# Expert results weighed, guarded and added inside the expert stage, then scattered to the output

## The chip, the cores and the metric

The kernel runs on one core of a Trainium2 chip. The metric is device time in microseconds (us) of one execution. The core has five engines that run side by side: TensorE (PE in the profile: matmuls, PEld its weight loads), VectorE (DVE), ScalarE (ACT), GpSimd (POOL) and SyncE (SP, which here issues most transfers). Sixteen DMA engines move data between HBM and SBUF.

## The reference

The reference is one block of a graph network with 2,500 nodes of 256 features and 80,000 edges: graph attention and a lambda layer give a new residual x, and a layer of eight experts is added to it. The last part is what the change touches (one expert per token, places given out in order, 391 places an expert):

```
h = layernorm(x)
probs = softmax(h @ gate_w + gate_b); idx = argmax(probs); prb = probs[idx]
pos = place of the token in the queue of its expert; kept = pos < C          # C = 391
buf[idx, pos] = h                                                            # dropped where not kept
hmid = relu(buf @ w1 + b1); ybuf = hmid @ w2 + b2                            # 256 -> 1024 -> 256
y = ybuf[idx, min(pos, C - 1)] * (prb * kept)
y = nan_to_num(y, nan=0, posinf=1e4, neginf=-1e4)
out = x + y
```

## The kernel before

The program is a row of stages with a barrier between them: `prepare`, `plan`, `project`, `lambdas`, `attend` (the edges; most of the time), `node_update`, `experts`, `combine`. Each stage gives every engine its own list of instructions, and semaphores order them.

`prepare` loads x and the weights on SP's queue and then (line 270) writes zeros over the buffer `d_in` in HBM, 3,128 rows of 1,024 bytes, since an expert's empty places must read as zero. `plan` starts with a small read on the same queue, the last destination of each group of edges into `n_ends_i` (line 387); VectorE casts it (line 431), and the plan is made from it.

`node_update` works on 20 tiles of 128 nodes. It forms the residual in `m.x`, its layer norm in `norms` and the gate; from the gate come `place_all` (the row of `d_in` for each token: expert x 391 + place, or a row behind the last expert for a token without a place), `m.slot` (the row to read back) and `m.share` (gate weight, zero without a place). GpSimd then scatters `norms` to `d_in` by 20 indirect DMAs (line 1419). SP has loaded the weights of experts 0 and 1.

`experts` runs over eight experts, with two buffers for weights and for rows, q = e % 2. SP loads an expert's rows from `d_in` into `f_rows` in four parts (98, 98, 98 and 97 rows, line 1648), the weights of expert e once the results of expert e-2 are formed (semaphore `y`). TensorE takes for each expert, in this order: transposes of the rows (line 1666; ScalarE copies them to `rowst`), 32 widening matmuls (line 1674; ScalarE's relu to `hid`), 32 narrowing matmuls (line 1680; ScalarE adds the bias to `yt`), transposes of the results (line 1688). VectorE copies these from PSUM to `f_y` (line 1717), and SP stores them to `d_out` in HBM.

`combine` goes over the 20 tiles of nodes again. GpSimd reads each tile's rows back from `d_out` by an indirect DMA (line 1760), ScalarE multiplies them by `m.share` (line 1791), and VectorE works on pairs of tiles: three tests (not a number, above the largest float, below its negative; lines 1771 to 1773), three predicated copies of 0, 1e4 and -1e4 (line 1778), the sum with `m.x` (line 1781). SP stores the pair to the output.

Of the kernel before, what the change touches and what calls it, by code (L numbers as in the profile page):

```python
# [57 lines left out]
TRASH = EXPERTS * CAP  # L58
LN_EPS = 1e-5
# [44 lines left out]


def over_fours(eng, body, tail=0):


    for n in range(4):
        body(n, n)  # L110
    with eng.Fori(1, TILES // 4 - tail) as it:  # L111
        for r in range(4):
            body(it * 4 + r, r)
    for n in range(TILES - 4 * tail, TILES):
        body(n, n % 4)


def turns(n, r):

    return n // 4 if isinstance(n, int) else (n - r) // 4  # L120
# [40 lines left out]
def memory(nc, ctx):  # L161
# [21 lines left out]
    m.slot = sb("slot", [P, TILES], I32)  # L183
    m.share = sb("share", [P, TILES])
# [23 lines left out]
    m.d_in = dram("d_in", (TRASH + PAD, DIM))  # L208
    m.d_out = dram("d_out", (TRASH, DIM))
# [3 lines left out]
def front_memory(nc, ctx, m):  # L213

    def sb(name, shape, dt=F32):
        return ctx.enter_context(nc.sbuf_tensor(name, shape, dt))

    m.w_lr = sb("w_lr", [P, 2, 2, ROW])
    m.w_q = sb("w_q", [P, 2, DIM])
    m.w_k = sb("w_k", [P, 2, DIM])  # L220
    m.w_v = sb("w_v", [P, 2, DIM])
    m.bv = sb("b_v", [P, DIM])
    m.bk_row = sb("b_k_row", [1, DIM])
    m.cols = sb("lambda_cols", [P, 2, 4])
    m.zero = sb("zero", [P, 2048])
# [13 lines left out]
def prepare(nc, ctx, m, a):  # L239
# [10 lines left out]
    with nc.Block() as block:  # L250
        @block.sync
        def _(sp):
# [12 lines left out]

            total = TRASH * DIM
            m.zero_stored = 16 * -(-total // (P * 2048))
            for lo in range(0, total, P * 2048):
                n = min(P * 2048, total - lo) // 2048
                sp.dma_start(m.d_in.rearrange("r c -> (r c)")[lo:lo + n * 2048].rearrange("(p c) -> p c", c=2048),  # L270
                             m.zero[0:n, :]).then_inc(m.prepared, 16)
# [4 lines left out]
        def _(pool):  # L276
            pool.memset(m.x[:, TILES - 1, :], 0.0).then_inc(s["ones"], 1)
            pool.memset(m.zero[:, :], 0.0).then_inc(s["ones"], 1)
# [1054 lines left out]
def node_update(nc, ctx, m, a):  # L1333
# [5 lines left out]
    s = sem_set(nc, m.sems, "upd", "init row den share out neg_part low_e mixps hid stats1 aggr1 var1 rstd1 turned x1 stats2 aggr2 var2 rstd2 shift norm normps normt logits gex gexed oh posps gate_chain placed scattered")  # L1339
# [18 lines left out]
    norms = sb("u_norms", [P, TILES, DIM])  # L1358
# [32 lines left out]
    with nc.Block() as block:  # L1391
        @block.sync
        def _(sp):
            for e in range(2):
                load_expert(sp, m, a, e, e)

        @block.gpsimd
        def _(pool):
            pool.memset(neghalf[:, :], -0.5).then_inc(s["init"], 1)
            pool.memset(go_on[:, :, :], 1.0).then_inc(s["init"], 1)  # L1400
            pool.wait_ge(s["init"], 2)
# [9 lines left out]
            for b in range(FOURS + 1):  # L1411
                if b < FOURS:
                    roots(b, "var1", ve1, rs1, "rstd1")
                if b >= 1:
                    roots(b - 1, "var2", ve2, rs2, "rstd2")
            pool.wait_ge(s["placed"], 1)
# [7 lines left out]
        def _(act):  # L1424
# [9 lines left out]
            def normals(b):  # L1434
                act.wait_ge(s["shift"], b + 1)
                for n in range(4 * b, 4 * b + 4):
                    act.activation(norms[:, n, :], m.x[:, n, :], ACT.Identity, bias=shift[:, n:n + 1], scale=rs2[:, n:n + 1]).then_inc(s["norm"], 1)
# [14 lines left out]
        def _(dve):  # L1452
# [36 lines left out]
            def residual(b):  # L1489
# [8 lines left out]
                for i in range(4):  # L1498
                    n = 4 * b + i
                    dve.wait_ge(s["turned"], n + 1)  # L1500
                    dve.scalar_tensor_tensor(out=m.x[:, n, :], in0=hid[:, q, i, :], scalar=rs1[:, n:n + 1], in1=mix(n),
                                             op0=ALU.mult, op1=ALU.add).then_inc(s["x1"], 1)
                for i in range(4):
                    dve.wait_ge(s["x1"], 4 * b + i + 1)
                    dve.bn_stats(st[:, i, :], m.x[:, 4 * b + i, :]).then_inc(s["stats2"], 1)
# [25 lines left out]
            by_tile = lambda t: t.rearrange("p (n e) -> p n e", n=TILES)  # L1531
            ch.step(dve.tensor_scalar(trash[:, :], m.tile_ids[:, :, 0], float(TRASH), None, ALU.add))
# [81 lines left out]
def experts(nc, ctx, m, a):  # L1614

    sb = lambda name, shape, dt=F32: ctx.enter_context(nc.sbuf_tensor(name, shape, dt))
    s = sem_set(nc, m.sems, "exp", "rows* rowst rowsb up hid down y yt yb stored*")
    w1, w2, b1, b2 = m.w1, m.w2, m.b1, m.b2
    rows = sb("f_rows", [P, 2, 4, DIM])
    rowst = sb("f_rowst", [P, 2, CAP])  # L1620
    hid = sb("f_hid", [P, FCH, CAP])
    yt = sb("f_yt", [P, 2, CAP])
    y = sb("f_y", [P, 2, 4, DIM])
    WL = 16 * 4

    def over_experts(eng, body):
        body(0, 0, 0)
        body(1, 1, 0)
        with eng.Fori(1, EXPERTS // 2) as it:
            body(it * 2, 0, it)  # L1630
            body(it * 2 + 1, 1, it)

    with nc.Block() as block:  # L1633
        @block.sync
        def _(sp):
            def store(e, q):
                for j, n in enumerate(CTS):
                    sp.wait_ge(s["yb"], e * 4 + j + 1)
                    settle(sp, m)
                    sp.dma_start(m.d_out[bass.ds(e * CAP + j * CT, n), :], y[0:n, q, j, :]).then_inc(s["stored"][q], 16)  # L1640

            def expert(e, q, turn):
                if later(e):
                    sp.wait_ge(s["y"], (e - 1) * 2)
                    settle(sp, m)
                    load_expert(sp, m, a, e, q)
                for j, n in enumerate(CTS):
                    sp.dma_start(rows[0:n, q, j, :], m.d_in[bass.ds(e * CAP + j * CT, n), :]).then_inc(s["rows"][q], 16)
                if later(e):
                    store(e - 2, q)  # L1650
            over_experts(sp, expert)
            for e in (EXPERTS - 2, EXPERTS - 1):
                store(e, e % 2)
            for q in range(2):
                sp.wait_ge(s["stored"][q], 64 * (EXPERTS // 2))

        @block.tensor
        def _(pe):
            def expert(e, q, turn):
                pe.wait_ge(s["rows"][q], (turn + 1) * 64)  # L1660
                if later(e) or e >= 1:
                    pe.wait_ge(s["y"], e * 2)
                    pe.wait_ge(s["rowsb"], e * 2)
# [4 lines left out]
                pe.wait_ge(m.weights_in[q], (turn + 1) * WL)  # L1668
                pe.wait_ge(s["rowsb"], e * 2 + 2)
                for f in range(FCH):  # L1670
                    if not (isinstance(e, int) and e == 0 and f < 2):
                        pe.wait_ge(s["hid"], e * FCH + f - 1)
                    for half in range(2):
                        last = pe.matmul(m.bank[2 + f % 2][:, 0:CAP], w1[:, q, half, f * P:f * P + P], rowst[:, half, :],  # L1674
                                         start=(half == 0), stop=(half == 1))
                    last.then_inc(s["up"], 1)
                for out in range(2):
                    for f in range(FCH):
                        pe.wait_ge(s["hid"], e * FCH + f + 1)
                        last = pe.matmul(m.bank[4 + out][:, 0:CAP], w2[:, q, f, out * P:out * P + P], hid[:, f, :],  # L1680
                                         start=(f == 0), stop=(f == FCH - 1))
                    last.then_inc(s["down"], 1)
                pe.wait_ge(s["y"], e * 2 + 2)
                for j, n in enumerate(CTS):
                    if j % 2 == 0 and not (isinstance(e, int) and e == 0):
                        pe.wait_ge(s["yb"], e * 4)
                    for out in range(2):
                        last = pe.transpose(m.bank[6 + j // 2][0:n, (j % 2) * DIM + out * P:(j % 2) * DIM + out * P + P],  # L1688
                                            yt[:, out, j * CT:j * CT + n], m.ident[:, :])
                    last.then_inc(s["yt"], 1)  # L1690
            over_experts(pe, expert)

        @block.scalar
        def _(act):
            def expert(e, q, turn):
                for half in range(2):
                    act.wait_ge(s["rowst"], e * 2 + 1 + half)
                    act.copy(rowst[:, half, :], m.bank[half][:, 0:CAP]).then_inc(s["rowsb"], 1)  # L1698
# [159 lines left out]
```

## Time and profile before

| what | value |
| --- | --- |
| median of 3 runs | 1972.6 us (1970.83 to 1974.89) |
| the profiled execution | 1972.54 us |
| its span, first to last instruction | 1970.5 us |
| mean granted clock of TensorE | 0.837 |
| busy over the span: TensorE, VectorE, ScalarE, GpSimd | 68%, 53%, 44%, 40% |
| `node_update` from about 1559 us, first read of rows | 1694.48 us |
| first transpose of `experts` | 1702.56 us |
| start of `combine` | 1909.95 us |

Busy shares are means over the whole span, and `attend` makes up most of it; the stages after it are read in windows of their own. The granted clock has two levels, 1.00 (2.4 GHz) and 0.50 (1.2 GHz). A timeline row gives the start, the duration, the engine, the line, the operation and, in brackets, how long the engine sat idle before and what ended that; SPq rows are DMA issues on SP's queue.

### The profile page before, as it was taken

What the parts mean: (1) busy time and instruction counts of PE and PEld (TensorE: products, weight loads), DVE (VectorE), ACT (ScalarE), POOL (GpSimd) and SP (SyncE); (2) the same over time, 40 slices, a digit from 0 to 9 for tenths busy, and PEclk for the clock granted to TensorE, in tenths of its full rate; (3) what the DMA queues carried; (4) which work ended last, traced back from release to release, by engine and by line L of the source; (5) the groups of instructions that cost most, each with busy time, mean ns of one, the idle gap of its engine ahead of it and who ended that gap; (6) DMA issues with size and microseconds to landing.
All of it is one profiled execution on the core that took longest, in us unless ns stands there. A gap on an engine that the chain in (4) does not pass through costs nothing. (4 is left out here: it accounts for less than half of the span.)

```text
span 1970.5 us, 26266 instructions
## 1 busy us (share of the span) xinstructions
PE 1337.4 (68%) x6025; PEld 943.9 (48%) x6025; DVE 1048.7 (53%) x2208; ACT 869.5 (44%) x3346; POOL 795.3 (40%) x907
## 2 busy tenths in 40 slices
PE   2599514677776677667777777677767786499950
PEld 1476303455555455545555555455545455255530
DVE  3670205667676567676766667576657284000017
ACT  0241000556566466555655566555559522122211
POOL 3111372454654556555555555464550222200014
PEclk9998757887988879898888789888888775699985
DMA  4220243455655556555555556465551410144303
GB/s 156 79 95 7 68 114 96 124 141 136 158 140 144 136 137 155 146 149 141 145 144 146 146 145 159 132 155 138 141 144 55 133 29 21 49 119 118 118 27 95
DMA packets 161283, 230.62 MB, mean 117 GB/s; under 512 B 36421, under 2 KB 134078, under 8 KB 160766
## 3 DMA queue, kind: packets, MB, share of 16 engines
q1 hardware_dynamic: 121220, 124.33, 22.4%
q0 software_dynamic: 37056, 102.46, 20.5%
q10 hardware_dynamic: 2880, 2.66, 0.4%
q14 instruction: 110, 0.89, 0.2%
q8 instruction: 17, 0.28, 0.1%
HBM read 186.36 MB, written 42.99 MB: 116 GB/s over the span
## 5 line engine op out<-in xcount | busy, mean ns | idle before, releaser
L1014 POOL DMA_INDIRECT e_xl<-d_xl,e_idx x704 | 668.7, 950 | 564.6 <-ACT e_prod L1308 329.5
L1308 ACT ACTIVATE e_prod<-e_xl,e_prod 128x64 f32<-128x64 f32 x2816 | 691.4, 334 | 7.0 <-issue 1.2
L1269 PE MATMUL bank<-e_prod,e_selt 128*128 128x260 f32 x1408 | 411.5, 437 | 129.8 <-ACT e_prod L1308 48.0
L1221 PE MATMUL bank<-e_xr,e_sel 128*128 128x256 bf16 x2112 | 346.8, 301 | 149.1 <-issue 66.1
L1269 PEld LDWEIGHTS bank<-e_prod,e_selt 128*128 128x128 f32 x1408 | 292.0, 215 | 220.0 <-issue 150.5
L1221 PEld LDWEIGHTS bank<-e_xr,e_sel 128*128 128x128 bf16 x2112 | 221.6, 107 | 263.4 <-issue 173.0
L1039 DVE TENSOR_TENSOR e_edge<-bank,e_xl 128x512 f32<-128x512 f32 x176 | 119.9, 681 | 302.6 <-remote 228.4
L1226 PE MATMUL bank<-e_xl,ident 128*128 128x256 f32 x704 | 243.9, 429 | 25.5 <-issue 19.7
L1056 DVE TENSOR_REDUCE e_score<-e_edge 128x16 f32<-128x1024 f32 x176 | 212.5, 1208 | 0.3
L1304 ACT ACTIVATE e_prod<-e_diff 128x16 f32<-128x16 f32 x176 | 39.2, 223 | 340.4 <-remote 235.0
L1226 PEld LDWEIGHTS bank<-e_xl,ident 128*128 128x128 f32 x704 | 123.7, 218 | 37.2 <-issue 24.7
L1717 DVE COPY f_y<-bank 98x256 f32<-98x256 f32 (+1 forms) x32 | 11.3, 416 | 227.8 <-PE bank L1688 227.8
L1064 DVE TENSOR_TENSOR e_selt<-bank,cyclic_cols 128x512 f32<-128x512 f32 x176 | 119.7, 680 | 0.0
L1045 DVE SCALAR_TENSOR_TENSOR e_edge<-bank,att_relu 128x512 f32<-128x512 f32 x176 | 119.3, 678 | 0.0
L1049 DVE SCALAR_TENSOR_TENSOR e_edge<-e_edge,bank 128x512 f32<-128x512 f32 x176 | 118.4, 673 | 0.0
L1297 ACT ACTIVATE e_rr<-e_drop 1x4 f32<-1x4 f32 x22 | 4.5, 204 | 236.4 <-DVE e_drop L1129 189.7
L1078 DVE SCALAR_TENSOR_TENSOR e_acc<-e_acc,keep_cols,bank 128x260 f32<-128x260 f32 x154 | 72.9, 473 | 67.3 <-remote 37.6
L1674 PE MATMUL bank<-f_rowst,w_rows 128*128 128x391 f32 x256 | 88.8, 505 | 5.5 <-ACT f_rowst L1698 4.9
L1750 POOL MEMSET c_subst<- 128x512 f32 x3 | 1.4, 523 | 220.7 <-POOLq L1633 220.7
L1680 PE MATMUL bank<-f_hid,w_rows 128*128 128x391 f32 x256 | 85.5, 491 | 0.0
L1674 PEld LDWEIGHTS bank<-f_rowst,w_rows 128*128 128x128 f32 x256 | 49.1, 194 | 41.9 <-issue 9.4
L1031 DVE TENSOR_SCALAR e_sel<-e_drow,lane 128x512 bf16<-128x512 bf16 x176 | 62.8, 357 | 9.4 <-DMA e_xr<-d_xr 9.4
(313 smaller groups left out, 1207.7 us busy)
## 6 DMA issues: line engine op xcount, KB each, us to landing
e_xr<-d_xr SPq DMA_DIRECT2D x176, 192.0 KB
d_hist<-e_acc SPq DMA_DIRECT2D x176, 130.0 KB
e_drow<-d_rel SPq DMA_DIRECT2D x176, 128.0 KB
w_rows<-in_L_ffn_w_dram SPq DMA_DIRECT2D x16, 1024.0 KB
e_xl<-d_xl,e_idx POOLq DMA_INDIRECT x704
e_rows<-d_rows SPq DMA_DIRECT2D x22, 192.5 KB
d_xr<-a_xr SPq DMA_DIRECT2D x20, 192.0 KB
d_in<-zero SPq DMA_DIRECT2D x3, 1024.0 KB
```

What stands on the lines that cost most here:

```text
L1014: pool.indirect_dma_start(xl[:, q.slot * G + g, :], None, m.d_xl, bass.IndirectOffsetOnAxis(ap=idx[p][:, at:at + 1], axis=0)).then_inc(gat ...
L1039: dve.tensor_tensor(edge[:, b, 2:4, :], ps_edge[b][1][:, :].rearrange("p (g c) -> p g c", g=2), xl[:, q.slot * G + 2:q.slot * G + 4, 0:DIM ...
L1045: dve.scalar_tensor_tensor(out=edge[:, b, 0:2, :], in0=ps_edge[b][0][:, :].rearrange("p (g c) -> p g c", g=2), scalar=0.0, in1=m.att_relu[ ...
L1049: dve.scalar_tensor_tensor(out=edge[:, b, 2:4, :], in0=edge[:, b, 2:4, :], scalar=0.0, in1=att_relu.unsqueeze(1).to_broadcast([P, 2, DIM]) ...
L1056: dve.tensor_reduce(score[:, p, :, q.at * G:q.at * G + G].rearrange("p h g -> p g h"), edge[:, b, :, :].rearrange("p g (h c) -> p g h c", ...
L1064: dve.tensor_tensor(selt[:, b, :, :], lane_up.unsqueeze(1).to_broadcast([P, G, P]), m.cyclic[:, bass.ds(q.k * G, G)].unsqueeze(2).to_broad ...
L1221: last = pe.matmul(out, sel[:, b, g * P:g * P + P], xr[:, r, part * DIM:part * DIM + DIM], start=(part == 0), stop=(part == 2 and g >= 2))
L1226: last = pe.matmul(out, m.ident[:, :], xl[:, q.slot * G + g, 0:DIM], start=False, stop=True)
L1269: last = pe.matmul(ps_agg[b], selt[:, b, g, :], flat(prod[:, b, g, :, :]), start=(g == 0), stop=(g == G - 1))
L1308: last = act.activation(prod[:, b, g, h, 0:HEAD], xl[:, q.slot * G + g, h * HEAD:h * HEAD + HEAD], ACT.Copy, scale=prod[:, b, g, h, HEAD:H ...
L1674: last = pe.matmul(m.bank[2 + f % 2][:, 0:CAP], w1[:, q, half, f * P:f * P + P], rowst[:, half, :], start=(half == 0), stop=(half == 1))
L1680: last = pe.matmul(m.bank[4 + out][:, 0:CAP], w2[:, q, f, out * P:out * P + P], hid[:, f, :], start=(f == 0), stop=(f == FCH - 1))
```

## The change

The stage `combine` and the buffer `d_out` go. A row of `d_in` becomes 516 numbers wide (2,064 bytes): the norm (256), the token's number plus one, its gate weight, two zeros, the residual (256). An empty place has number zero. `node_update` forms the residual and the norm in this packed tile, scatters whole packed rows, and stores the residual of all tokens to the output by six DMAs on SP's queue (for tokens without a place this is the result). The fill in `prepare` covers 3,132 packed rows in seven DMAs.

`experts` is written out for eight experts, and its order is new: on TensorE the results of expert e-1 are transposed after the widening of expert e, then the rows of expert e+1, then expert e is narrowed. `rowst` has two buffers. VectorE takes each half (two parts of 98 rows) of the transposed results: product with the gate weight from the row, three tests, three predicated copies, sum with the residual from the row. GpSimd scatters the sums to the output by indirect DMA, with the token numbers as indices; a number out of range (empty place) is left out. SP reads an expert's rows in four parts of 98.

```diff
-    m.d_in = dram("d_in", (TRASH + PAD, DIM))
-    m.d_out = dram("d_out", (TRASH, DIM))
+    m.d_in = dram("d_in", (TRASH + PAD, PACK))
...
+            for lo in range(0, TRASH + ZERO_ROWS, P * ZERO_ROWS):
+                n = min(P * ZERO_ROWS, TRASH + ZERO_ROWS - lo) // ZERO_ROWS
+                sp.dma_start(m.d_in[lo:lo + n * ZERO_ROWS, :].rearrange("(p r) c -> p r c", r=ZERO_ROWS),
+                             m.zero[0:n, :, :]).then_inc(m.prepared, 16)
...
+    pack = sb("u_pack", [P, TILES, PACK])
+    norms = pack[:, :, 0:DIM]
+    x1 = pack[:, :, HEAD_COLS:PACK]
...
+            for b in range(FOURS):
+                sp.wait_ge(s["x1"], 4 * b + 4)
+                if b < FOURS - 1:
+                    sp.dma_start(a.out[4 * b * P:(4 * b + 4) * P, :].rearrange("(t p) c -> p t c", p=P), x1[:, 4 * b:4 * b + 4, :]).then_inc(s["kept"], 16)
...
                 pool.indirect_dma_start(m.d_in, bass.IndirectOffsetOnAxis(ap=place_all[:, n:n + 1], axis=0),
-                                        norms[:, n, :], None).then_inc(s["scattered"], 16)
+                                        pack[:, n, :], None).then_inc(s["scattered"], 16)
...
-            ch.step(dve.tensor_copy(m.slot[:, :], at[:, :]))
-            dve.tensor_tensor(m.share[:, :], best[:, :], kept[:, :], ALU.mult)
+            dve.tensor_tensor(pack[:, :, DIM + 1], best[:, :], kept[:, :], ALU.mult).then_inc(s["packed"], 1)
...
+            def load_rows(e):
+                q = e % 2
+                if e >= 2:
+                    sp.wait_ge(s["out"], (e - 1) * 2)
+                for j in range(4):
+                    lo = e * CAP + j * CT
+                    sp.dma_start(rows[0:CT, q, j, :], m.d_in[lo:lo + CT, :]).then_inc(s["rows"][q], 16)
+            load_rows(0)
+            load_rows(1)
+            for e in range(2, EXPERTS):
+                sp.wait_ge(s["y"], (e - 1) * 2)
+                load_expert(sp, m, a, e, e % 2)
+                load_rows(e)
...
+        @block.gpsimd
...
+            for e in range(EXPERTS):
+                q = e % 2
+                pool.wait_ge(s["index"], 2 * e + 2)
+                for j, n in enumerate(CTS):
+                    if j % 2 == 0:
+                        pool.wait_ge(s["out"], 2 * e + j // 2 + 1)
+                    pool.indirect_dma_start(a.out, bass.IndirectOffsetOnAxis(ap=index[0:n, q, j:j + 1], axis=0), out[0:n, q, j, :], None,
+                                            bounds_check=NODES - 1, oob_is_err=False).then_inc(s["stored"][q], 16)
...
+            for e in range(EXPERTS):
+                widen(e)
+                if e >= 1:
+                    turn_back(e - 1)
+                if e + 1 < EXPERTS:
+                    turn_rows(e + 1)
+                narrow(e)
+            turn_back(EXPERTS - 1)
...
+            def results(e, i):
+                q, two, k = e % 2, slice(2 * i, 2 * i + 2), 2 * e + i
+                one, flaw = ys[0:CT, two, :], bad[0:CT, :, two, :]
+                dve.wait_ge(s["yt"], e * 4 + 2 * i + 2)
...
+                dve.tensor_tensor(one, m.bank[6 + i][0:CT, :].rearrange("p (j c) -> p j c", j=2),
+                                  rows[0:CT, q, two, DIM + 1:DIM + 2].to_broadcast([CT, 2, DIM]), ALU.mult).then_inc(s["shared"], 1)
+                dve.wait_ge(s["shared"], k + 1)
+                dve.tensor_tensor(flaw[:, 0, :, :], one, one, ALU.not_equal).then_inc(s["tested"], 1)
...
+                for p in range(3):
+                    dve.copy_predicated(one, flaw[:, p, :, :], subst[0:CT, p, :, :]).then_inc(s["mended"], 1)
...
+                dve.tensor_tensor(out[0:CT, q, two, :], one, rows[0:CT, q, two, HEAD_COLS:PACK], ALU.add).then_inc(s["out"], 1)
+            for e in range(EXPERTS):
+                tokens(e)
+                if e >= 1:
+                    results(e - 1, 0)
+                    results(e - 1, 1)
...
```

`turn_rows(e)` transposes the rows of expert e and waits for their read; `widen`, `narrow` and `turn_back` hold the matmuls and transposes of before. `tokens(e)` makes the scatter indices from the token numbers.

## Rows read from the trace of the kernel before

**Rows 1.** The page: its first line.
```profile
span 1970.5 us, 26266 instructions
```

**Rows 2.** Windows: the scatter to `d_in`, one expert period, `combine`.
```profile
core 0: us, PE busy (x) PEld busy (x) DVE busy (x) ACT busy (x) POOL busy (x), PEclk, DMA share, GB/s
...
1664.00:1689.30 25.30, 0.00 (x0) 0.00 (x0) 0.00 (x0) 0.00 (x0) 19.31 (x20) 0.50 0.27 98
...
1731.70:1756.15 24.45, 23.07 (x81) 13.59 (x81) 1.42 (x4) 6.75 (x12) 0.00 (x0) 1.00 0.41 121
1910.00:1970.50 60.50, 0.00 (x0) 0.00 (x0) 41.89 (x70) 10.16 (x20) 31.11 (x43) 0.50 0.28 86
```

**Rows 3.** Timeline of one expert (start us, us, engine line operation).
```profile
1729.27 1.08 PE L1688 MATMUL bank<-ident,f_yt 128*98 128x128 f32 x8 [0.68 <-ACT f_yt L1707]
...
1729.96 1.42 DVE L1717 COPY f_y<-bank 98x256 f32<-98x256 f32 x4 [66.06 <-PE bank L1688]
...
1730.19 0.84 PE L1666 MATMUL bank<-ident,f_rows 98*128 98x98 f32 x8
...
1731.70 10.77 PE L1674 MATMUL bank<-f_rowst,w_rows 128*128 128x391 f32 x32 [0.67 <-issue]
...
1742.32 10.69 PE L1680 MATMUL bank<-f_hid,w_rows 128*128 128x391 f32 x32
```

**Rows 4.** Timeline: the last expert's narrowing and its results.
```profile
1889.44 10.69 PE L1680 MATMUL bank<-f_hid,w_rows 128*128 128x391 f32 x32
...
1901.57 1.42 DVE L1717 COPY f_y<-bank 98x256 f32<-98x256 f32 x4 [23.11 <-PE bank L1688]
```

**Rows 5.** Timeline of `combine`, VectorE: one pair and the start of the next.
```profile
1957.74 0.69 DVE L1771 TENSOR_TENSOR c_bad<-c_ys 128x512 int32<-128x512 f32 x1
...
1961.83 0.69 DVE L1781 TENSOR_TENSOR c_out<-c_ys,x_rows 128x512 f32<-128x512 f32 x1
1962.43 0.68 DVE L1771 TENSOR_TENSOR c_bad<-c_ys 128x512 int32<-128x512 f32 x1
```

**Rows 6.** The page, costliest groups: a tensor_tensor that reads a bank.
```profile
L1039 DVE TENSOR_TENSOR e_edge<-bank,e_xl 128x512 f32<-128x512 f32 x176 | 119.9, 681 | 302.6 <-remote 228.4
```

**Rows 7.** The gathers of `combine` into `c_y`: time to landing.
```profile
DMA to landing us min/median/max: 2.7/2.9/3.6
```

**Rows 8.** Windows: 1699 to 1702, within the first read of rows.
```profile
1699.00:1702.00 3.00, 0.00 (x0) 0.00 (x0) 0.00 (x0) 0.00 (x0) 0.00 (x0) 0.50 0.07 24
```

**Rows 9.** Windows: the zero-fill of `d_in` at the start.
```profile
14.00:21.00 7.00, 0.00 (x0) 0.00 (x0) 1.77 (x8) 0.00 (x0) 4.16 (x11) 1.00 1.01 424
```

**Rows 10.** Timeline: the first read of rows and the first expert.
```profile
1694.48 3.38 SPq L1648 DMA_DIRECT2D f_rows<-d_in  x8
...
1702.56 1.56 PE L1666 MATMUL bank<-ident,f_rows 98*128 98x98 f32 x8 [42.65 <-DMA f_rows<-d_in]
...
1717.90 10.69 PE L1680 MATMUL bank<-f_hid,w_rows 128*128 128x391 f32 x32
```

**Rows 11.** Windows: TensorE's granted clock about two idle times.
```profile
1582.00:1584.00 2.00, 0.00 (x0) 0.00 (x0) 1.89 (x9) 0.00 (x0) 1.70 (x2) 0.89 0.43 119
1584.00:1588.00 4.00, 0.00 (x0) 0.00 (x0) 3.97 (x9) 2.11 (x2) 2.19 (x3) 0.50 0.29 74
1588.00:1607.00 19.00, 18.20 (x37) 10.73 (x38) 16.60 (x46) 4.08 (x6) 1.98 (x2) 0.50 0.00 0
...
1702.60:1709.80 7.20, 6.53 (x16) 4.05 (x17) 0.00 (x0) 1.56 (x3) 0.00 (x0) 0.50 0.04 15
1709.80:1716.00 6.20, 6.20 (x20) 3.50 (x20) 0.00 (x0) 2.88 (x5) 0.00 (x0) 1.00 0.00 0
```

**Rows 12.** Timeline of the start: the read into `n_ends_i` and who waits.
```profile
16.83 0.91 SPq L387 DMA_DIRECT2D n_ends_i<-in_dst_dram  x1
...
24.88 0.48 DVE L431 CAST n_ends<-n_ends_i 1x625 f32<-1x625 int32 x1 [2.67 <-DMA n_ends_i<-in_dst_dram]
```

More of the change, by code:

```diff
@@ L1635, in _ @@
         def _(sp):
[L1636 to L1650, printed above, removed]
@@ L1657, in _, with turn_rows @@
         @block.tensor
         def _(pe):
[L1659 to L1662, printed above, removed]
+            def turn_rows(e):
+                q = e % 2
+                pe.wait_ge(s["rows"][q], (e // 2 + 1) * 64)
+                if e >= 1:
                     pe.wait_ge(s["rowsb"], e * 2)
@@ L1675, in expert, with narrow @@
                                          start=(half == 0), stop=(half == 1))
                     last.then_inc(s["up"], 1)
-                for out in range(2):
+            def narrow(e):
+                q = e % 2
+                for to in range(2):
+                    if e >= 1:
+                        pe.wait_ge(s["y"], 2 * e - 1 + to)
                     for f in range(FCH):
-                        pe.wait_ge(s["hid"], e * FCH + f + 1)
-                        last = pe.matmul(m.bank[4 + out][:, 0:CAP], w2[:, q, f, out * P:out * P + P], hid[:, f, :],
+                        if to == 0:
+                            pe.wait_ge(s["hid"], e * FCH + f + 1)
+                        last = pe.matmul(m.bank[4 + to][:, 0:CAP], w2[:, q, f, to * P:to * P + P], hid[:, f, :],
@@ L1681, in expert, with turn_back @@
                                          start=(f == 0), stop=(f == FCH - 1))
                     last.then_inc(s["down"], 1)
+            def turn_back(e):
                 pe.wait_ge(s["y"], e * 2 + 2)
[L1684 to L1689, printed above, removed]
-                    last.then_inc(s["yt"], 1)
@@ L1691, in _ @@
-            over_experts(pe, expert)
+                for j in range(4):
+                    if j % 2 == 0 and e >= 1:
+                        pe.wait_ge(s["shared"], 2 * e - 1 + j // 2)
+                    for to in range(2):
+                        last = pe.transpose(m.bank[6 + j // 2][0:CT, (j % 2) * DIM + to * P:(j % 2) * DIM + to * P + P],
+                                            yt[:, to, j * CT:j * CT + CT], m.ident[:, :])
+                    last.then_inc(s["yt"], 1)
+            pe.wait_ge(s["blank"], 1)
@@ L1702, in expert @@
                     act.activation(hid[:, f, :], m.bank[2 + f % 2][:, 0:CAP], ACT.Relu, bias=b1[:, q, f:f + 1]).then_inc(s["hid"], 1)
[L1703 to L1705 removed]
+                if e + 1 < EXPERTS:
+                    keep_rows(e + 1)
+                for to in range(2):
+                    act.wait_ge(s["down"], e * 2 + to + 1)
+                    if e >= 1:
                         act.wait_ge(s["yt"], e * 4)
[L1707 removed]
@@ L1810 @@
+            dve.wait_ge(s["blank"], 4)
+            for e in range(EXPERTS):
+                tokens(e)
+                if e >= 1:
+                    results(e - 1, 0)
+                    results(e - 1, 1)
+            for i in range(2):
+                results(EXPERTS - 1, i)
 _INS = ["x", "src", "dst", "L0_gnn_W_l", "L0_gnn_W_r", "L0_gnn_att", "L0_gnn_bias", "L0_gnn_gamma", "L0_gnn_beta",
@@ L1836, in graph_block @@
             back_memory(nc, back, m)
-            for stage in (node_update, experts, combine):
+            for stage in (node_update, experts):
                 with ExitStack() as buffers:
```

199 lines of the change are left out of this document (65 added, 134 removed).

## The prediction

> **What bounds the kernel now.** I read the stage windows first, then the timeline of one expert, then the chain that ended last; all I need lies in the last 410 us and the first 25. The span is 1970.5 us [rows 1]; the profiled execution took 1972.54, so 2.04 us lie around the span, and the median of the runs shown, 1972.6, is the same time. I sum against 1972.5. In the expert stage TensorE is the bound: in one period of 24.45 us it is busy 23.07, VectorE only 1.42 and GpSimd not at all, at full granted clock [rows 2]. The timeline shows what a period is: widening matmuls (line 1674) from 1731.70 to 1742.32, 10.62 us; narrowing ones (line 1680) 10.69; then the transposes of the results, 0.92, those of the next expert's rows, 0.84, and two short waits for ScalarE [rows 3]. The next rows are in SBUF long before, because `f_rows` is free as soon as its transposes are over. After the narrowing of the last expert ends at 1900.13 another 70.4 us pass [rows 1, 4]: stores, a stage boundary and `combine`, which holds VectorE 41.89 and TensorE 0 of 60.5 us [rows 2].
>
> **The change, part by part.** *The end, a gain.* `combine` goes, with the stores to `d_out` and the reads back; its weighing, guards and sum move to VectorE inside `experts`. What is left after the last narrowing: 1.44 us until VectorE has the transposed results (1900.13 to 1901.57) [rows 4], then two halves of guard work, then two scatters issued by GpSimd and their landing. A half does what a pair of tiles does in `combine`, on the same 512 elements a partition: from its first test to the start of its sum 4.09 us (1957.74 to 1961.83), and 0.60 more until the next half can start [rows 5]. New is the product from PSUM: 681 ns, the mean of a tensor_tensor of this form that reads a bank [rows 6], and about 0.09 us of waiting for it, as between the guard copies. A half is 5.46 us, two are 10.9. An issue by GpSimd comes every 1.27 us (25.3 us for 20) [rows 2], an indirect DMA lands 2.9 us after it [rows 7]; I allow 0.6 for waking GpSimd and for the end; the tail is 1.4 + 10.9 + 0.1 + 1.3 + 2.9 + 0.6 = 17.2 us. That is 53.2 less than 70.4. The last scatter has 97 rows; if it ran on one DMA engine, as the 97-row read does (24 GB/s at a share of 0.07, [rows 8]), its 97 KB would need 4.1 us, and the tail 21.
>
> *A new wait in the middle, a loss.* Weight, number and residual now lie in `f_rows`, so a buffer is free only when `results` of its expert has made its last sum. SP's `load_rows(e)` waits for both counts of `out` of expert e-2. TensorE's order is widen(e), turn_back(e-1), turn_rows(e+1), narrow(e). Now turn_rows(e+1) needs the rows that SP may only read after results(e-1), and results(e-1) can only begin after turn_back(e-1), the instruction just ahead. So in expert steps 1 to 6 TensorE stands from turn_back until VectorE's whole guard work and a full read are over; behind turn_rows in its queue stand the 32 narrowing matmuls, which need none of it, and ScalarE waits for those. On SP nothing urgent is behind the wait: the weights of e were issued before it. The wait: 0.69 us from the first transpose to VectorE (1729.27 to 1729.96) [rows 3], 10.9 + 0.1 of guards, 0.2 to wake SP, and the read. The trace has no read of this size. Four parts of 98 rows by 2,064 bytes are 809 KB; at 424 GB/s, the rate of the fill at the start [rows 9], 1.9 us, at two thirds of it 2.9; fixed are about 2.5 of the 2.9 us in which an indirect DMA of 131 KB lands [rows 7]. I take 5.0. Lower end 2.9 (that landing alone), upper 8.1: the first read before (1694.48 to 1702.56) [rows 10]. The latter is long because of the part with 97 rows, whose single engine goes on alone [rows 8]; the new code reads 98 rows in each part, so the row of 2.9 is the nearer. The wait is 0.69 + 11.0 + 0.2 + 5.0 = 16.9 us.
>
> *The clock after the wait.* TensorE stands still from 1582 to 1588, and the last 4 us of that show 0.50, the 1.2 GHz level. When the experts begin, after a long idle time, it works 7.2 us at 0.50 before 1.00 (2.4 GHz) returns [rows 11]. At half speed 7.2 us do 3.6 us of work, so each wait costs 3.6 more, in the matmuls right behind it. Bounds: nothing, if the clock does not fall; 9.5, if a stretch as long as the 19 us at 0.50 from 1588 follows each wait [rows 11]. There TensorE's matmuls came with gaps; narrowing behind transposes is like the start of the experts, so 3.6.
> The Trainium skill (TensorE: Matmul & The Clock Gate, "HAM oscillation — how this bites in real kernels") speaks against this change: it tells that a transfer wait between bursts of matmuls makes each burst start cold, and that the price is paid once per burst. By that rule all six waits pay, and the sum is the forecast; the row alone shows one payment, and with none in the middle the sum would be 2011. The trace agrees at the two places shown.
>
> *Expert steps in sum.* Before, from the first transpose to the end of the last narrowing: 1702.56 to 1900.13 [rows 4, 10], 197.6 us. After: step 0 is 26.0 (1702.56 to 1728.59, with its cold start) [rows 10] plus 0.9 for turn_rows(1), which now stands in it: 26.9. Steps 1 to 6: 10.6 widen + 16.9 wait + 0.9 turn_rows + 10.7 narrow + 3.6 clock = 42.7 each, 256.2. Step 7 has no turn_rows and no wait: 10.6 + 0.9 + 10.7 = 22.2. Together 305.3, which is 107.7 more. Without any wait it would be 26.9 + 7 x 22.2 = 182.3: the order by itself saves 15.3, since the copies of ScalarE are then covered.
>
> *The first read.* 8.1 us become the 5.0 above, since only expert 0 is waited for and the 97-row part is gone: minus 3.1.
>
> *The fill at the start.* `d_in` gets rows of 2,064 bytes: 6.46 MB of zeros for 3.20, on SP's queue, ahead of `n_ends_i`. That small read is issued at 16.83, and VectorE, otherwise ready, waits until 24.88 for it [rows 12], while the queue drains at 424 GB/s [rows 9]. Everything in `plan` hangs on it. If the queue drains in order, 3.26 MB more delay it by 7.7 us. Below: 0, if small reads pass. I take 7.7.
>
> *The scatter to d_in* keeps 20 issues of doubled rows. Its engines were at 0.27 and the issues set the pace [rows 2], so only the last landing grows: plus 1. If GpSimd worked twice as long on doubled rows, plus 19.3 [rows 2].
>
> *At nothing:* six stores of the residual to the output, 2.56 MB, go out while `node_update` computes and in the 25.3 us of the scatter [rows 2]; without that cover they would cost about 6 us at 424 GB/s. The new small operations, a memset, a column of numbers, and a cast less in the gate chain, come to well under 1 us. GpSimd's scatters inside the experts (5 us of each step) run on an idle engine.
>
> **Sum.** 1972.5 + 107.7 - 53.2 + 7.7 - 3.1 + 1.0 = 2032.6 us: slower.
>
> **Rivals.**
> *Waits, but no cold restarts:* 6 x 3.6 less, 2011. For it speaks that matmuls directly precede and follow; against it the 0.50 inside a gap of 6 us, much shorter than 16.9 [rows 11].
> *Doubled rows dear:* the read takes 8.1 (plus 18.6 in six waits), or the scatter doubles (plus 18.3): about 2051. For it: rows 2,064 bytes long have no example in the trace; against it: the long read is explained by one engine [rows 8].
> *Faster:* turn_rows(e+1) finds its rows and TensorE never stands. Then the experts take 182.3, 15.3 less than before, and the whole is 1972.5 - 15.3 - 53.2 + 7.7 - 3.1 + 1.0 = 1909.6. It decides from a wait of 10.5 us downwards: six of those use up the 63 us that this sum gains (without the clock). The guards alone are 11.0, and the code puts them ahead of the read, so little speaks for it: only guards at less than half their measured time and a read that takes next to nothing.
>
> **How the numbers follow.** Forecast 0.66 (2033); no cold restart 0.12 (2011); doubled rows dear 0.17 (2051); faster 0.05 (1910). A measurement of this kernel tells about 0.2%, 4 us, from no change. Everything but the last is slower: faster 0.05, same 0.01, slower 0.94. The range reaches from below the second case to above the third, 2006 to 2060; both bounds of the clock with both of the read would be wider, but hold little together.
>
> **What would show it.** The timeline after must have, in steps 1 to 6, an idle time of TensorE of about 16 us between the transposes of results and those of rows, ended by the DMA into `f_rows`, and a granted clock of 0.50 at its end; VectorE halves of 5.5 us; none in step 7; `n_ends` at about 32.6 us; some 17 us from the last narrowing to the end. A gap under 10 us, a clock that stays at 1.00, or `n_ends` at 25 would make terms of the sum wrong; a TensorE without gaps the whole forecast.

## The result, and the profile after

The changed kernel takes 2026.1 us, the median of ten runs (2012.8 to 2039.9), and the kernel before 1969.8 on the same chip (ten runs, 1955.9 to 1974.9): a ratio of 1.029, with a 95% interval of 1.026 to 1.033, so 57.7 us slower. Four later runs of it gave 1.030 [1.022, 1.038]. The prediction's 2032.6 against 1972.5 was a ratio of 1.0305.

The page's first line and, below it, the timeline of expert step 1 in the changed kernel (TensorE, VectorE and SP; the gaps marked leave out ScalarE, GpSimd and repeated guard operations).
```profile
span 2008.8 us, 25755 instructions
```
```profile
1719.82 10.69 PE L1678 MATMUL bank<-f_rowst,w_rows 128*128 128x391 f32 x32
...
1730.35 1.04 PE L1700 MATMUL bank<-ident,f_yt 128*98 128x128 f32 x8
...
1730.98 0.69 DVE L1756 TENSOR_TENSOR f_ys<-bank,f_rows 98x512 f32<-98x512 f32 x1 [34.39 <-PE bank L1700]
...
1736.35 0.68 DVE L1756 TENSOR_TENSOR f_ys<-bank,f_rows 98x512 f32<-98x512 f32 x1
...
1741.08 0.69 DVE L1771 TENSOR_TENSOR f_out<-f_ys,f_rows 98x512 f32<-98x512 f32 x1
1741.80 1.64 SPq L1634 DMA_DIRECT2D f_rows<-d_in  x4
...
1747.09 1.56 PE L1667 MATMUL bank<-ident,f_rows 98*128 98x98 f32 x8 [15.70 <-DMA f_rows<-d_in]
...
1748.44 12.19 PE L1690 MATMUL bank<-f_hid,w_rows 128*128 128x391 f32 x32
...
1760.47 1.80 PE L1678 MATMUL bank<-f_rowst,w_rows 128*128 128x391 f32 x5
```
Before, the transposes of the next rows stood right behind those of the results [rows 3]. Now read downwards from 1730.35: the results are transposed, VectorE runs two halves of guard work (1730.98 to 1736.35 is one, 5.37 us), SP issues the read as soon as the second sum is over, and TensorE's next instruction starts at 1747.09, 16.7 us after turn_back began. The bracket names what ended the idle time, the DMA into `f_rows`. Nothing that narrowing needs was missing in most of that time (ScalarE's last relu ends at 1731.1); it only stood behind turn_rows in the queue.

The chain of waits of the last stages says how often (engine, line, what it waited for: us in total, times, longest):
```profile
PE bank L1667 <- DMA f_rows<-d_in: 135.9, 7, 41.4
```
The longest, 41.4, is the wait for the first rows, ahead of the experts. The other six are the expert steps: 94.5 us, 15.7 each.

The windows of the same step show the granted clock (PEclk) in the wait and behind it:
```profile
core 0: us, PE busy (x) PEld busy (x) DVE busy (x) ACT busy (x) POOL busy (x), PEclk, DMA share, GB/s
1730.40:1734.40 4.00, 0.98 (x9) 0.73 (x7) 3.08 (x6) 0.59 (x1) 0.00 (x0) 0.99 0.00 0
1734.40:1738.40 4.00, 0.00 (x0) 0.00 (x0) 3.79 (x7) 0.00 (x0) 0.95 (x1) 0.50 0.00 0
...
1747.10:1749.10 2.00, 2.00 (x9) 1.74 (x10) 0.34 (x2) 0.90 (x2) 0.00 (x0) 0.50 0.09 2
1749.10:1751.10 2.00, 2.00 (x4) 1.01 (x3) 0.00 (x0) 0.07 (x1) 0.00 (x0) 0.50 0.00 0
1751.10:1753.10 2.00, 2.00 (x7) 1.28 (x6) 0.00 (x0) 0.00 (x0) 0.00 (x0) 0.93 0.00 0
```
The clock is at 0.50 (1.2 GHz) for most of the wait, and the matmuls behind it run some 4.3 us at that level (4.0, and 0.28 of the last window's 2.0, from its 0.93). The first 4 us behind each of the other five waits show 0.50 as well.

The end, where `combine` stood before [rows 2, 4, 5] (PE, VectorE and GpSimd, from the last widening on):
```profile
1965.02 10.69 PE L1678 MATMUL bank<-f_rowst,w_rows 128*128 128x391 f32 x32
1975.55 1.04 PE L1700 MATMUL bank<-ident,f_yt 128*98 128x128 f32 x8
```
```profile
1976.42 10.70 PE L1690 MATMUL bank<-f_hid,w_rows 128*128 128x391 f32 x32
...
1988.48 0.69 DVE L1756 TENSOR_TENSOR f_ys<-bank,f_rows 98x512 f32<-98x512 f32 x1 [1.44 <-PE bank L1700]
1989.15 2.16 POOL L1655 DMA_INDIRECT out_dram<-f_out,f_index  x1 [0.30 <-issue]
1989.20 0.69 DVE L1759 TENSOR_TENSOR f_bad<-f_ys 98x512 int32<-98x512 f32 x1
1989.81 1.75 DVE L1760 TENSOR_SCALAR f_bad<-f_ys 98x512 int32<-98x512 f32 x1
...
1999.88 0.69 DVE L1771 TENSOR_TENSOR f_out<-f_ys,f_rows 98x512 f32<-98x512 f32 x1
2001.43 0.95 POOL L1655 DMA_INDIRECT out_dram<-f_out,f_index  x1 [2.52 <-DVE f_out L1771]
2002.68 2.16 POOL L1655 DMA_INDIRECT out_dram<-f_out,f_index  x1 [0.30 <-issue]
```
Step 7 has no turn_rows, and narrowing follows turn_back at once (1975.55, 1976.42). It ends at 1987.12, and 21.7 us later the span is over, where it was 70.4.

At the start, the conversion of `n_ends_i`, to set beside its row of before [rows 12], and the first read (SP's issue, TensorE's start), to set beside [rows 10]:
```profile
32.77 0.48 DVE L413 CAST n_ends<-n_ends_i 1x625 f32<-1x625 int32 x1 [10.83 <-DMA n_ends_i<-in_dst_dram]
```
```profile
1688.03 3.82 SPq L1634 DMA_DIRECT2D f_rows<-d_in  x8
...
1693.59 0.73 PE L1667 MATMUL bank<-ident,f_rows 98*128 98x98 f32 x3 [41.44 <-DMA f_rows<-d_in]
```

Where the time went, between the two profiled executions (1970.5 and 2008.8 us of span, 38.3 more):

| stretch | before | after | difference | predicted |
|---|---|---|---|---|
| start to the first gather of `attend` | 229.4 | 236.8 | +7.4 | +7.7 |
| `attend` (first gather to the memset of `u_neghalf`) | 1329.8 | 1312.5 | -17.3 | 0 |
| from there to the first read of rows | 135.3 | 138.7 | +3.4 | +1.0 |
| first read | 8.1 | 5.6 | -2.5 | -3.1 |
| experts, first transpose to last narrowing | 197.6 | 293.5 | +96.0 | +107.7 |
| what is left after it | 70.4 | 21.7 | -48.7 | -53.2 |

The code of `attend` is the same in both. Its length differs from one execution to the next (below); without its 17.3 us the two profiles differ by 55.6, about what the medians do.

### The profile page after: what moved, and what is told of

The parts are those of the page before. It is cut to its first block and busy times, and to the rows that moved or that the text cites. A ratio compares the mean times of both kernels' runs of the same rounds, so it can differ in the third digit from the quotient of the medians.

```text
span 2008.8 us, 25755 instructions
## 1 busy us (share of the span) xinstructions
PE 1345.7 (67%) x6025; PEld 950.4 (47%) x6025; DVE 1075.9 (54%) x2250; ACT 861.2 (43%) x3326; POOL 808.3 (40%) x901
## 3 DMA queue, kind: packets, MB, share of 16 engines
q1 hardware_dynamic: 118228, 127.65, 22.1%
## 5 line engine op out<-in xcount | busy, mean ns | idle before, releaser
L1251 PEld LDWEIGHTS bank<-e_prod,e_selt 128*128 128x128 f32 x1408 | 287.8, 213 | 231.3 <-issue 164.9
L1655 POOL DMA_INDIRECT out_dram<-f_out,f_index x32 | 44.3, 1384 | 271.0 <-DVE f_out L1771 218.2
L1667 PE MATMUL bank<-ident,f_rows 98*128 98x98 f32 x64 | 11.8, 360 | 135.9 <-DMA f_rows<-d_in 135.9
L1756 DVE TENSOR_TENSOR f_ys<-bank,f_rows 98x512 f32<-98x512 f32 x16 | 11.0, 687 | 161.6 <-PE bank L1700 161.6
L1690 PE MATMUL bank<-f_hid,w_rows 128*128 128x391 f32 x256 | 95.6, 535 | 0.0
L1667 PEld LDWEIGHTS bank<-ident,f_rows 98*128 98x128 f32 x64 | 9.7, 213 | 138.1 <-DMA f_rows<-d_in 95.9
```

Source lines behind the costliest of these rows:

```text
L1251: last = pe.matmul(ps_agg[b], selt[:, b, g, :], flat(prod[:, b, g, :, :]), start=(g == 0), stop=(g == G - 1))
L1690: last = pe.matmul(m.bank[4 + to][:, 0:CAP], w2[:, q, f, to * P:to * P + P], hid[:, f, :], start=(f == 0), stop=(f == FCH - 1))
```

## The experiments

Each ratio is to the kernel before, run on the same chip in the same session.

**A third row buffer.** The wait is taken away at its cause: `f_rows` gets three buffers, so that the rows of e+1 are read while expert e-1 is still in the buffer of its own. The read also moves ahead of the weights in SP's queue.
```
-    rows = sb("f_rows", [P, 2, 4, PACK])
+    rows = sb("f_rows", [P, 3, 4, PACK])
...
-                q = e % 2
-                if e >= 2:
-                    sp.wait_ge(s["out"], (e - 1) * 2)
+                q = e % 3
+                if e >= 3:
+                    sp.wait_ge(s["out"], (e - 2) * 2)
...
+            load_rows(2)
             for e in range(2, EXPERTS):
+                if e >= 3:
+                    load_rows(e)
                 sp.wait_ge(s["y"], (e - 1) * 2)
                 load_expert(sp, m, a, e, e % 2)
-                load_rows(e)
```


> The changed kernel with a third buffer for the packed rows, so that the read for expert e waits for the sums of expert e-3 only, and stands ahead of the weights in SP's queue. Theory (the wait is one for a free buffer): all six idle times of TensorE of 15.5 to 16 us go, the granted clock stays at 1.00, a step is 22.2 us for 40.7, and the time falls by about 6 x 18.5 = 111 us, to some 1915. Rival (packed rows of 2,064 bytes are dear to read or scatter): the idle times stay or shrink by less than a third, since bytes and issues are the same; about 1990 to 2026. Rival (the new order of TensorE is itself slow): steps stay well above 24.5 us though no read is waited for.

Measured: 1913.3 us, ratio 0.975 [0.968, 0.982]. TensorE's timeline of one step:
```profile
1739.54 0.84 PE L1670 MATMUL bank<-ident,f_rows 98*128 98x98 f32 x8
1740.22 10.72 PE L1693 MATMUL bank<-f_hid,w_rows 128*128 128x391 f32 x32
1750.78 10.69 PE L1681 MATMUL bank<-f_rowst,w_rows 128*128 128x391 f32 x32
1761.31 1.03 PE L1703 MATMUL bank<-ident,f_yt 128*98 128x128 f32 x8
1762.18 0.84 PE L1670 MATMUL bank<-ident,f_rows 98*128 98x98 f32 x8
```
A step is 22.64 us (1739.54 to 1762.18), with no idle time, against 40.87 in the changed kernel. Six times 18.2 is 109 us; 0.975 against 1.029 is 107. The wait for the buffer is all of the loss, and without it the change gains. Its time is close to that of the rival called faster (1910, at 0.05 in the prediction), which asked for a wait that two buffers do not allow.

**Narrowing ahead of the transposes of rows.** The wait stays, and the work that does not need it is put in front.
```
+                narrow(e)
                 if e + 1 < EXPERTS:
                     turn_rows(e + 1)
-                narrow(e)
```
ScalarE's copies of the rows move behind its additions in the same way.


> The changed kernel with the narrowing of expert e ahead of the transposes of the rows of e+1 on TensorE, and ScalarE's order to suit. Nothing else is changed, the read still waits for the guards. Theory: guards and read (16.7 us from the first transpose of results to the first of rows) now run beside 10.5 us of narrowing; about 5 us of idle time remain in a step, ScalarE's copies (1.6 us) are no longer covered, and a step is 31 to 32 us: about 55 us less than the changed kernel, close to 1972. Rival (guards and read are slowed by TensorE's work, or the read is not what is waited for): a step stays near 40 us.

Measured: 1974.4 us, ratio 1.005 [1.001, 1.009]. TensorE's timeline of one step:
```profile
1733.32 10.70 PE L1690 MATMUL bank<-f_hid,w_rows 128*128 128x391 f32 x32
1749.97 1.56 PE L1667 MATMUL bank<-ident,f_rows 98*128 98x98 f32 x8 [5.94 <-DMA f_rows<-d_in]
1752.15 12.67 PE L1678 MATMUL bank<-f_rowst,w_rows 128*128 128x391 f32 x32 [0.62 <-issue]
...
1784.21 13.70 PE L1678 MATMUL bank<-f_rowst,w_rows 128*128 128x391 f32 x32 [0.62 <-issue]
```
Its windows in the idle time and behind it:
```profile
1744.00:1749.90 5.90, 0.03 (x1) 0.00 (x0) 0.00 (x0) 0.59 (x1) 3.13 (x2) 0.94 0.82 241
...
1752.10:1754.10 2.00, 1.95 (x3) 1.17 (x4) 0.00 (x0) 0.00 (x0) 0.00 (x0) 0.50 1.29 215
```
Narrowing covers 10.7 us of the wait, 5.9 remain, and 0.6 for ScalarE's copies is uncovered again. The widening behind the shorter wait still takes 12.67 instead of 10.69, and the clock is at 0.50 in it. The idle times of the six steps are 5.1 to 6.7 us and the widenings behind them 12.7 to 13.8, so the shorter waits cost no less in clock than those of 15.7. A step is 32.1 us (1752.15 to 1784.21).

**No guards.** The tests and the replacing copies are left out (this kernel does not guard against bad values); product and sum stay. It measures what the guards weigh in the wait.
```
-                dve.tensor_tensor(flaw[:, 0, :, :], one, one, ALU.not_equal).then_inc(s["tested"], 1)
...
-                    dve.copy_predicated(one, flaw[:, p, :, :], subst[0:CT, p, :, :]).then_inc(s["mended"], 1)
```


> The changed kernel without the three tests and the three predicated copies; product and sum stay, so values that are no numbers or infinite are not replaced. Theory: a half on VectorE falls from 5.4 us to about 1.4, the wait from 16.7 to about 8.8 us, and the time by 6 x 8 + 8 at the end = 56 us, to about 1970. Rival (the read makes the wait, the guards run beside it): the wait stays within 2 us of 16.7 and only the end gets shorter, by 8 us.

Measured: 1967.8 us, ratio 1.003 [0.999, 1.008], by the ratios 51 us less than the changed kernel where 56 were expected. TensorE, VectorE and SP in one step:
```profile
1746.38 1.04 PE L1700 MATMUL bank<-ident,f_yt 128*98 128x128 f32 x8
...
1749.07 0.69 DVE L1761 TENSOR_TENSOR f_out<-f_ys,f_rows 98x512 f32<-98x512 f32 x1
...
1749.78 1.66 SPq L1634 DMA_DIRECT2D f_rows<-d_in  x4
```
```profile
1755.14 1.56 PE L1667 MATMUL bank<-ident,f_rows 98*128 98x98 f32 x8 [7.72 <-DMA f_rows<-d_in]
1756.49 12.85 PE L1690 MATMUL bank<-f_hid,w_rows 128*128 128x391 f32 x32
```
From turn_back to turn_rows it is 8.76 us for 16.74: the guards are 8.0 of the wait, the read from SP's issue to TensorE 5.4 here and 5.3 in the changed kernel. Even with VectorE's work nearly gone, a wait with a low clock behind it is left, because the read comes after it.

**Keeping TensorE at work.** In steps 1 to 6, 22 matmuls whose result nobody uses are put into the wait, ahead of turn_rows (each is two instructions, so the row has 44). The wait stays as long as it was; only the idle time in it goes.
```
+                if 1 <= e < EXPERTS - 1:
+                    for _ in range(22):
+                        pe.matmul(m.bank[0][:, 0:CAP], w1[:, e % 2, 0, 0:P], rowst[:, e % 2, 0, :], start=True, stop=True)
```


> The changed kernel with 22 matmuls whose results nobody uses (128x391, 14.4 us at full clock) on TensorE between the transposes of results and those of rows, in the six steps with a wait. Theory: they fill idle time only, the clock stays at 1.00, and transposes plus narrowing take 11.6 us for 13.4: about 11 us less than the changed kernel. Rival (the time behind the wait is long for another reason than the clock): it stays at 13.4, and the time of the whole as well.

Measured: 2005.9 us, ratio 1.016 [1.007, 1.025]. TensorE's timeline of one step, and the window behind the wait:
```profile
1744.96 1.04 PE L1700 MATMUL bank<-ident,f_yt 128*98 128x128 f32 x8
1745.83 14.61 PE L1711 MATMUL bank<-f_rowst,w_rows 128*128 128x391 f32 x44
1761.74 0.90 PE L1667 MATMUL bank<-ident,f_rows 98*128 98x98 f32 x8 [1.30 <-DMA f_rows<-d_in]
1762.48 10.72 PE L1690 MATMUL bank<-f_hid,w_rows 128*128 128x391 f32 x32
1773.05 10.69 PE L1678 MATMUL bank<-f_rowst,w_rows 128*128 128x391 f32 x32
```
```profile
1761.80:1773.00 11.20, 11.20 (x40) 6.77 (x41) 0.34 (x2) 1.46 (x3) 0.00 (x0) 1.00 0.02 2
```
The wait is 16.78 us as before, but what follows runs at 1.00: 11.31 us from turn_rows to the next widening (1761.74 to 1773.05) for 13.38 in the changed kernel (1747.09 to 1760.47). That is 2.1 us in this step; the six steps together take 231.7 us (1734.43 to 1966.15) for 245.2, so 13.5 less. The ratios differ by more, 1.3% or 26 us, with intervals that nearly touch; I take the trace's 13.5 for the clock. That the rest is the spread of the runs is not shown.

**A shorter read.** The read takes the 260 columns of input, number and weight, and not the 256 of the residual; the sum adds the normalised rows in the residual's place. It halves the bytes of the read and changes nothing else in the wait.
```
-                    sp.dma_start(rows[0:CT, q, j, :], m.d_in[lo:lo + CT, :]).then_inc(s["rows"][q], 16)
+                    sp.dma_start(rows[0:CT, q, j, 0:HEAD_COLS], m.d_in[lo:lo + CT, 0:HEAD_COLS]).then_inc(s["rows"][q], 16)
```


> The changed kernel with only the first 260 numbers of a packed row read into SBUF (1,040 bytes for 2,064); the sum takes the norm in place of the residual, so the output is another one. Theory (of the 5.3 us of a read, 2.5 are fixed and the rest goes by bytes): the read takes about 3.9 us and the wait 15.3 for 16.7; 6 x 1.4 = 8 us less. Rival (doubled rows are dear): the read falls to below 3 us, 14 us less or more. Rival (the read is all fixed time): no change of the wait.

Measured: 2014.2 us (two runs), ratio 1.033 [1.020, 1.046]. The time of so few runs says nothing here; the chain of waits does:
```profile
PE bank L1667 <- DMA f_rows<-d_in: 124.9, 7, 39.7
```
Without the first, 85.2 us in six, 14.2 each, so 1.5 less than 15.7. The bytes of a read went from 809 to 408 KB, so 401 KB cost 1.5 us, some 260 GB/s. If the time goes in proportion to the bytes, the 809 KB are 3.1 of the 5.3 us and 2.2 are fixed, an estimate: halving the rows again would not end the wait.

**The fill behind the small read.** The zeros for `d_in` are issued behind `n_ends_i` on SP's queue, in the changed kernel; the same move was also made in the third-buffer kernel, and later in the kernel before.
```
             sp.dma_start(ends_i[:, :], a.dst.rearrange("(g e) -> g e", e=P)[:, P - 1:P].rearrange("g e -> e g"),
                          allow_slow_non_contiguous=True).then_inc(s["ends"], 16)
+            for lo in range(0, TRASH + ZERO_ROWS, P * ZERO_ROWS):
...
+                             m.zero[0:n, :, :]).then_inc(m.prepared, 16)
             sp.wait_ge(s["tables"], 1)
```


> The changed kernel with the seven fills of zeros issued behind the small read into n_ends instead of ahead of it. Theory (the queue drains in order, and the fill delays the plan): VectorE has n_ends at about 22 us for 32.8, since it is ready at 22.2, and every later stage starts about 10.5 us earlier. Rival (something else holds n_ends back): it still comes near 32 us.

> The third buffer and the later fill together. If the two work as by themselves: 18.5 us less in each of six steps and 10.5 less at the start, about 1905 us, 65 less than the kernel before. If the kernel's ends collide (the fill with the gathers of the plan, the reads with the weights), less.

Measured: 1990.4 us, ratio 1.023 [1.014, 1.033], for the move alone, and 1872.2, ratio 0.961 [0.956, 0.967], for the third buffer with it. The conversion of `n_ends_i` in the first of them:
```profile
22.14 0.47 DVE L413 CAST n_ends<-n_ends_i 1x625 f32<-1x625 int32 x1
```
It comes 10.6 us earlier than in the changed kernel and waits for nothing. So the small read does not pass a fill that is issued ahead of it. But the second kernel was expected at 1905, 65 us below the kernel before, and took 33 us less. Part of that is the session, in which the kernel before took 1957.5: by the ratio the gain is some 75 us, 10 more than expected, no more than the interval leaves open. In its profile `attend` took 1291.8 us, in the one with the move alone 1278.1, where all others had 1309 to 1333. So there was a new question: does the place of the fill also shorten `attend`? Five more runs went to it.

> The kernel before with the fill of d_in issued behind the read of n_ends. Theory A (the place of the fill only shifts the start): n_ends is converted at about 22.1 us instead of 24.88, everything behind it is 2.8 us earlier, ratio to before 0.9986, attend as long as in the other profiles (1309 to 1333 us). Theory B (the place of the fill also shortens attend, whose profiles with the later fill took 1278 and 1292 us): 20 to 50 us less, ratio 0.975 to 0.99.

> The changed kernel with a third row buffer, its fill where the change has it, once more, beside the next kernel on the same chip. Both theories: some 0.973 of before. It is the base for the next run.

> The third buffer with the fill behind the read of n_ends, once more, on the same chip as its base. Theory A (shift alone): 10.6 us below the run with the third buffer alone. Theory B (attend shorter too): 30 to 50 us below it, with attend at 1280 to 1292 us against 1309 or more.

> The kernel before, unchanged, profiled a second time. If the length of attend varies between executions whatever the place of the fill (theory A), this profile may well lie outside 1309 to 1333 us; if the early fill makes attend long (theory B), it lies inside. Ratio 1.

> The changed kernel, unchanged, profiled a second time. Expert steps 1 to 6 take 40.9 us each as in the first profile, n_ends is converted at 32.8 us, the tail is 21 to 22 us; attend as said for the run before. Ratio to before 1.03.

Measured: the kernel before with its fill later, 1953.3 us beside 1951.2, ratio 1.002 [0.999, 1.006]. The third buffer 1901.5 us, 0.972 [0.966, 0.977], and on the same chip with the later fill 1886.8, 0.968 [0.963, 0.973]: by the ratios 8 us apart. The kernel before and the changed one again, 0.998 [0.993, 1.003] and 1.030 [1.022, 1.038]. The second profile of the changed kernel repeats the first: 40.87 us a step, `n_ends` at 32.9, a tail of 21.7. The start and end of `attend` in two of the profiles, first the kernel before again, then with its fill later (min/median/max ns, first to last start in us):
```profile
L1014 POOL DMA_INDIRECT e_xl<-d_xl,e_idx x704: 940/946/1322, 230.7 to 1475.6; - x176
L1399 POOL MEMSET u_neghalf<- x1: 106/106/106, 1545.8 to 1545.8; 128x4 f32 x1
```
```profile
L1014 POOL DMA_INDIRECT e_xl<-d_xl,e_idx x704: 940/946/1287, 227.1 to 1449.7; - x176
L1399 POOL MEMSET u_neghalf<- x1: 107/107/107, 1521.8 to 1521.8; 128x4 f32 x1
```
`attend` took 1315.1 us in the one and 1294.7 in the other. The profiles stand apart, as theory B had it: 1278 to 1295 us in the four with the later fill (one of them 1292.4), 1309 to 1333 in the ten others. The times do not follow: the kernel before shows no gain from the move, not even the 2.8 us by which everything starts earlier, where theory B had 20 to 50; and the third buffer's 8 us are near theory A's 10.6 and not 30 to 50. In the one profile of the kernel before with its fill later, part of what `attend` saved is lost again behind it: `node_update` takes 115.6 us to its first scatter, and 107.1 in the second profile of the kernel before. So the shift of 10.6 us is shown, in the place where it arises; a gain in time from `attend` is not, and why its length goes with the place of the fill in the profiles stays open. With the fill in one place it still differs by up to 24 us between profiles, and the six timed runs of the third buffer in its second session reach from 1877 to 1939 us. The kernel with the third buffer and the later fill is the fastest, ratio 0.961 in one session and 0.968 in the other.

## Why the prediction was right

*The new wait* was right in mechanism and size. I had 16.9 us from turn_back to turn_rows; step 1 has 16.74, the six 16.8 in the mean (15.7 idle behind 1.04 of transposes). Its parts hold too: a half of guard work 5.37 for 5.46, the read 5.3 for 5.0. The third buffer removes it and the loss with it; the experiment without guards removes 8.0 us of VectorE's part, the short read 1.5 of the transfer's.

The Trainium skill (DMA: Bandwidth & Descriptors, "Anatomy of one DMA — SWDGE (gpsimd) path") fits a transfer issued by GpSimd as about 2.0 us fixed and the bytes at 436 GB/s; an estimate by it for 809 KB is 3.9 us. The trace shows 5.3 for these four DMAs of SP: by the estimate from the short read, the fixed part of 2.2 agrees, and the rate, some 260 GB/s, does not.

*The clock* was right in mechanism and too dear. All six waits are followed by matmuls at 0.50, with a narrowing of 12.2 to 12.5 us for 10.72, so the rival without cold restarts is refuted. But the term "3.6 us" was sized from the start of the experts, 7.2 us at the low level [rows 11]; behind the wait of step 1 it is 4.3. Step 1 pays 2.1 us by the comparison with the kernel that keeps TensorE at work, and the mean of the six is 2.3: such a step took 40.87 us (1719.82 to 1965.02, six of them) for 42.7. Of the 1.83 that were too much, 1.3 are the clock, 0.36 the transposes and narrowing (11.24 in the third-buffer kernel, not 0.9 + 10.7, as the end of a matmul overlaps the next start), the rest wait and widening. Six times 1.83 is 11 of the 11.7 us by which the expert term was missed (96.0 for 107.7); steps 0 and 7 were 26.2 for 26.9 and 22.1 for 22.2.
The Trainium skill's page (TensorE: Matmul & The Clock Gate, "HAM oscillation — how this bites in real kernels") said that the price falls once per burst; the trace agrees, with six of six at some 2 us.

*The tail* was sized 4.5 us too short: 21.7 for 17.2. The two halves took 12.1 for 10.9, because one test ran 1.75 us (1989.81) where the same test takes 0.42 elsewhere. From the last sum to GpSimd's issue it is 0.86, where I had 0.1. From the issue of the last scatter to the end it is 6.1 us (2002.68 to 2008.8) where I had 2.9 and 0.6 of slack: the scatter lands after 4.5 us, and 1.6 more pass to the end. That 21.7 is close to the 21 that I gave for a slow last scatter is luck, as the windows show (DMA share and GB/s at the end of a row): first while the 97 rows of expert 6 are on their way, then from the last issue on.
```profile
1995.00:1996.00 1.00, 0.00 (x0) 0.00 (x0) 0.97 (x3) 0.00 (x0) 0.00 (x0) 0.50 0.06 25
2002.60:2008.80 6.20, 0.00 (x0) 0.00 (x0) 0.00 (x0) 0.00 (x0) 2.16 (x1) 0.50 0.05 1
```
The 97 rows of expert 6 go at 25 GB/s with a share of 0.06, about one engine of sixteen, and land 8.3 us after their issue; those of experts 2, 4 and 5 land after 8.2 to 8.8. So one engine does carry a scatter of 97 rows that has rows to write, as I supposed. The last one, of expert 7, has almost none (1 GB/s, so nearly all of its places must be empty) and lands after 4.5 us, like those of experts 0, 1 and 3. With its places filled the tail would be some 3.8 us longer, an estimate from 8.3 and 4.5.

*The other terms:* the fill 7.4 for 7.7, shown by its move; the first read -2.5 for -3.1. From the end of `attend` to the first read I had +1.0 and find +3.4, of which 1.0 is the scatter and its landing. The other 2.4 lie in `node_update`, and are not the change: its time to the first scatter is 107.4 us here, 105.0 before, and 105.1 in the second profile of the third buffer with the later fill, which has all of the change's extra work there. By and large it goes with the granted clock of that stretch: 0.66 here, 0.68 before, 0.70 in that third-buffer profile; and the kernel before took 107.1 at 0.66 in its second profile and 115.6 at 0.62 with its fill later. So the stores of the residual cost nothing that shows. Doubled rows were not dear, in the read or in the scatter.

The sum came out near because two errors had opposite signs: -11.7 in the experts, +4.5 in the tail, and +2.7 elsewhere. Without `attend` the profiles differ by 55.6 us, and 60.1 were predicted.

## What to carry to other kernels

When a value that is used late is packed into a buffer that used to come free early, count the buffers again: the loss here was not the added work on VectorE (22.6 us of step hide it) but that the buffer's next read waits for it, and a third buffer turned +2.9% into -2.5%. In a queue that runs in order, look at what stands behind the waiting instruction: putting narrowing ahead of it won back 2.4% without memory. Price the clock of a restart from the stretch that most resembles it, and a term of a big stage against repeated profiles.

## What the runs showed of the hardware

- Behind idle times of TensorE of 5.1 to 6.7 us (narrowing first) its matmuls ran at 0.50, the 1.2 GHz level, as they did behind 15.7 us; with 44 matmul instructions in the wait and 1.0 to 1.7 us idle the matmuls behind all six ran at 1.00, the 2.4 GHz level.
- An indirect scatter by GpSimd with 97 rows holds it for 2.16 us, with rows to write (1989.15) or hardly any (2002.68); those with 98 rows hold it for 0.95 to 1.26 (2001.43 is one). The 97-row scatter lands after 8.2 to 8.8 us where rows are written, at 25 GB/s with a DMA share of 0.06, and after 4.5 where hardly any are.
- The VectorE test of 1.75 us occurs at the same instruction in all six profiles of the new kernels with two row buffers and the guards, and in each it starts 0.7 us into the 97-row scatter that GpSimd issues (1989.15 and 1988.68 in the two of the changed kernel). In the four profiles with a third buffer that scatter starts behind the tests, beside the copies; there no test takes more than 0.42, and the scatter takes 2.41. That the one holds up the other fits all ten, but no run was made to test it.
- `node_update` took 105.0 to 116.0 us to its first scatter in the profiles, with a mean granted clock of 0.70 to 0.62; `attend`, the same code in all, took 1309 to 1333 us in ten profiles and 1278 to 1295 in the four with the later fill.
